# Two softmax attention stages of a decoder: tokens turned behind the scores, attention rows turned back ahead of the maxima, weighted values in a ring of six banks

## The chip, the cores and the metric

One core of a Trainium2 chip runs the whole kernel. The metric is the device time of one execution in microseconds, the median of several runs. The engines are called PE (TensorE), DVE (VectorE), ACT (ScalarE), POOL (GpSimd) and SP (SyncE); each works through its own list of instructions in the order in which it is written, and semaphores tie the lists together.

## What is computed

A decoder of two layers on 32 sequences of 128 tokens with 128 features. Each layer is an attention on itself, a cross attention with softmax, and a feed-forward, each followed by a residual sum and a layer norm. The change touches the two cross attentions:

```python
q, k, v = proj(query, Wq, bq), proj(key, Wk, bk), proj(value, Wv, bv)      # 16 heads of 8
scores = jnp.einsum('bhqd,bhkd->bhqk', q, k) / jnp.sqrt(8.0)
attn = jax.nn.softmax(scores, axis=-1)
out = jnp.einsum('bhqk,bhkd->bhqd', attn, v).transpose(0, 2, 1, 3).reshape(B, S, 128)
x = _layernorm(x + out @ Wo.T + bo)
```

The last feed-forward is a mixture of 8 experts with 2 chosen for each token and a capacity for each expert; the second softmax stage also computes the routing and sends every token's row to its two slots in memory.

## The kernel before

Six stages (L0a, L0x, L0f, L1a, L1x, L1f) each give a program for every engine, cut into steps, and `merged` lists in which order the steps of the stages follow each other; the list is the same on all engines. L0x and L1x are made by `softmax_attention`, and one step of it is called a **slot** here. Slot t works at once on several sequences, at different ages:

- PE (`tensor`): `scores(t)` multiplies keys by queries into four banks (L352) and then subtracts the row maxima by a product with a selector matrix (L357); then, in L1x, `routed` (L411 to L427); `output(t-3)` (L436, L437); `turned(t+3)` transposes the next tokens (L343); `row_scores(t+2)` makes the bf16 scores from which the maxima are taken, two banks (L373), then `max_turned(t+1)` (L389), `project(t+3)` (L381 to L383), the other two banks of row scores, and `weighted(t-1)`, probabilities by values (L399).
- DVE (`vector`): `turn(t-2)` transposes the weighted values out of their bank and takes reciprocals (L662, L664); `maxima(t+2)` of groups 0 and 1 (L655); `turn_back(t-2)` transposes the divided values (L669); `moments(t-3)` (L674 to L678); maxima of groups 2 and 3. In L1x the routing follows: `chosen_first`, `chosen_second` and `placed`, once in four slots each.
- POOL (`gpsimd`): `normalise(t-2)` divides the weighted values (L293), `residual(t-2)` (L302), `spread(t-3)` makes the layer norm's scale and shift from the moments (L307 to L314), `expand(t+3)` spreads the queries over four masks (L287), and in L1x, from slot 13 on, `dispatch` sends one sequence of tokens to its slots by two indirect DMAs (L280).
- ACT (`scalar`): the layer norm of sequence t-4 (L521), four exponentials (L516), and the copies of projections, tokens and maxima out of PSUM.

PSUM has eight banks. Five form a ring for the four key banks and four row banks of a slot, in the order of `turns`; a user waits until the bank's last user has been read (`bank_free`). Of the other three, one holds projections and transposes (`p_pj`), one the weighted values (`p_pv`) and one the output (`p_y`). So `scores(t)` waits, through its fourth bank, for the maxima of group 2 of sequence t+1, which DVE takes in slot t-1.

```python
turns = [(kind, n, g) for t in STEPS for kind, n in (("keys", t), ("rows", t + 2)) if live(n) for g in range(4)]
return pool5[place[kind, n, g] % 5][:, :]
```

Steps of other stages lie between the slots: in `merged`, one step of L0f follows each of L0x's slots 8 to 17 (10 slots) and one step of L1f each of L1x's slots 5 to 12 (8 slots). On POOL each of these steps is one subtraction of a high part (L28).

## Time and profile before

| what | value |
|---|---|
| median of three runs | 1265.55 us (1264.61 to 1268.59) |
| the profiled execution | 1263.84 us |
| its span | 1262.1 us |
| mean granted clock of TensorE | 0.938 of full |
| busy: PE, DVE, ACT, POOL | 85%, 56%, 50%, 46% of the span |
| L0x, 32 slots | first `scores` at 180.16 us, last at 345.17 us |
| L1x, 32 slots | first `scores` at 817.03 us, last at 1005.54 us |

The span is the time from the first to the last instruction; 1.7 us lie around it. Busy shares are means over stages with different limits, so a change inside a slot is read from the timeline of that slot: from where one `scores` starts to where the next starts.

### The profile page before, as it was taken

Reading aid. Unit: us, or ns where it says so; the run is one execution under the profiler, and the core shown is the slowest. Engines: PE = TensorE matmul, PEld = TensorE weight load, DVE = VectorE, ACT = ScalarE, POOL = GpSimd, SP = SyncE. Lnnn points to the kernel's source line nnn. Section 1 sums busy time; section 2 is a strip of 40 time slices with the busy share of each in tenths; the row PEclk is TensorE's granted clock in tenths of the full one; section 3 lists DMA queues with packets and bytes.
Section 4 is the critical chain, followed back from the end, with each engine's and each line's share of the span. In section 5 each row is a group of like instructions: output and inputs, shape, how many; then the busy total and the mean of one; then the engine's idle time right before and its main releaser. Section 6 shows DMA issues by size and latency. Waiting matters only on the chain.

```text
span 1262.1 us, 31873 instructions
## 1 busy us (share of the span) xinstructions
PE 1071.3 (85%) x12052; PEld 831.7 (66%) x12052; DVE 705.9 (56%) x1992; ACT 627.5 (50%) x1467; POOL 585.0 (46%) x1107
## 2 busy tenths in 40 slices
PE   5899989999889999999788988788878722999955
PEld 4788856666668888888656655566555522999942
DVE  2576756887754464455556665578888850211203
ACT  3566636777633333333266676566655511444413
POOL 1444434775520000011357775446777773466643
PEclk9899959999989999999889999999999965999978
DMA  8500003000000000000000000040111104122224
GB/s 259 169 3 2 3 9 109 15 15 15 3 16 1 1 1 1 1 1 1 13 11 2 2 2 2 8 153 24 36 42 38 32 26 78 36 55 36 57 91 134
DMA packets 44826, 47.43 MB, mean 38 GB/s; under 512 B 7466, under 2 KB 37957, under 8 KB 43300
## 3 DMA queue, kind: packets, MB, share of 16 engines
q1 hardware_dynamic: 39092, 38.32, 11.0%
q0 software_dynamic: 4864, 6.08, 1.7%
q8 instruction: 99, 1.62, 0.5%
q10 hardware_dynamic: 720, 0.98, 0.2%
q14 instruction: 51, 0.42, 0.1%
HBM read 25.42 MB, written 21.45 MB: 37 GB/s over the span
## 4 chain that ended last, share of the span: by engine, by line
PE 59%; DVE 17%; issue 10%; ACT 6%; POOL 5%; DMA 2%; ACTq 0%; POOLq 0%; SPq 0%; DVEq 0%
PE bank L35 18%; PE bank L1722 6%; PE bank L352 4%; DVE L1x_nmax L655 4%; DVE L0x_nmax L655 3%; PE bank L1141 3%; PE bank L842 2%; PE bank L1162 2%; PE bank L878 2%; PE bank L373 2%; PE bank L838 2%; POOL slots L280 2%; PE bank L1423 2%; PE bank L1171 1%; ACT L1a_probs L917 1%
## 5 line engine op out<-in xcount | busy, mean ns | idle before, releaser
L1669 POOL DMA_INDIRECT pairs<-L1f_yo,L1f_xg x88 | 87.9, 998 | 75.5 <-DVE L1f_yo L1806 50.4
L35 PE MATMUL bank<-L0f_a_high,L0f_h_high 128*128 128x512 f32 x256 | 102.1, 399 | 3.8 <-DVE L0f_a_low L28 3.8
L1370 POOL TENSOR_TENSOR L0f_vare<-L0f_mv,C_eps 128x4 f32<-128x4 f32 x8 | 2.2, 277 | 217.1 <-DVE L0f_mv L1530 217.1
L655 DVE TENSOR_REDUCE L0x_nmax<-bank 128x4 bf16<-128x512 f32 x128 | 81.3, 677 | 38.3 <-PE bank L373 38.3
L35 PE MATMUL bank<-L0f_a_high,L0f_h_low 128*128 128x512 f32 x256 | 100.6, 393 | 0.0
L35 PE MATMUL bank<-L0f_a_low,L0f_h_high 128*128 128x512 f32 x256 | 100.5, 392 | 0.0
L655 DVE TENSOR_REDUCE L1x_nmax<-bank 128x4 bf16<-128x512 f32 x128 | 81.2, 678 | 26.1 <-PE bank L373 26.1
L516 ACT ACTIVATE L1x_probs<-bank 128x512 f32<-128x512 f32 x128 | 73.0, 603 | 21.7 <-PE bank L357 21.7
L516 ACT ACTIVATE L0x_probs<-bank 128x512 f32<-128x512 f32 x128 | 73.0, 602 | 19.0 <-PE bank L357 18.9
L1722 PEld LDWEIGHTS bank<-L1f_w,L1f_hid 128*120 128x120 f32 x704 | 80.0, 183 | 1.0
L1722 PE MATMUL bank<-L1f_w,L1f_hid 128*120 128x128 f32 x704 | 80.6, 273 | 0.0
L1806 DVE TENSOR_TENSOR L1f_yo<-bank,L1f_xg 120x512 f32<-120x512 f32 (+1 forms) x24 | 15.5, 647 | 105.2 <-PE bank L1722 105.2
L280 POOL DMA_INDIRECT slots<-C_xs,L1r_idx x64 | 64.1, 1002 | 19.4 <-issue 17.1
L917 ACT ACTIVATE L1a_probs<-bank 128x512 f32<-128x512 f32 x128 | 66.3, 610 | 2.4 <-PE bank L842 2.3
L1561 DVE SCALAR_TENSOR_TENSOR L0f_a<-bank,L0f_sh,L0f_gate 128x512 f32<-128x512 f32 x32 | 23.9, 747 | 76.8 <-PE bank L35 40.7
L1237 ACT ACTIVATE L0a_ex<-bank,L0a_lnm 128x256 f32<-128x256 f32 x128 | 50.2, 475 | 22.6 <-PE bank L1141 22.6
L1763 ACT CAST L1f_x_high<-bank 128x480 fp32r<-128x480 f32 (+1 forms) x24 | 12.7, 527 | 94.7 <-PE bank L1698 94.7
L35 PEld LDWEIGHTS bank<-L0f_a_high,L0f_h_high 128*128 128x128 f32 x256 | 48.5, 189 | 16.8 <-DVE L0f_a_low L28 7.2
L780 POOL TENSOR_TENSOR L1a_xs<-C_xs,L1a_sc 128x256 f32<-128x256 f32 x64 | 50.9, 816 | 16.7 <-PE bank L852 16.5
L352 PE MATMUL bank<-L1x_qm,L1x_kT 32*128 32x512 f32 x256 | 37.9, 659 | 23.8 <-DVE L1x_nmax L655 23.8
L1771 ACT ACTIVATE L1f_hid<-bank 128x480 f32<-128x480 f32 (+1 forms) x96 | 51.3, 539 | 12.3 <-PE bank L35 8.8
L1491 ACT ACTIVATE L0f_a<-bank,L0f_sh 128x512 f32<-128x512 f32 x32 | 22.1, 690 | 69.3 <-PE bank L35 69.3
(305 smaller groups left out, 3118.6 us busy)
## 6 DMA issues: line engine op xcount, KB each, us to landing
slots<-L0a_void SPq DMA_DIRECT2D x4, 1340.6 KB, 17.8
L1f_xg<-slots SPq DMA_DIRECT2D x8, 670.3 KB, 6.0
pairs<-L0a_zero SPq DMA_DIRECT2D x4, 1024.0 KB, 18.8
L1f_w<-in_e SPq DMA_DIRECT2D x2, 2048.0 KB, 10.7
L1f_ab<-pairs SPq DMA_DIRECT2D x16, 256.0 KB, 3.7
L0x_c<-in_ctx SPq DMA_DIRECT2D x32, 64.0 KB, 1.9
L1x_c<-in_ctx SPq DMA_DIRECT2D x32, 64.0 KB, 2.2
C_xs<-C_xs SPq DMA_DIRECT2D x32, 64.0 KB, 1.8
```

The costliest lines, as they stand in the source:

```text
L35: mm = pe.matmul(out, w.bitcast(F32R), x.bitcast(F32R), start=start and k == 0, stop=stop and k == 2)
L280: pool.indirect_dma_start(rt.parts[2], bass.IndirectOffsetOnAxis(ap=rt.idx[:, k, n:n + 1], axis=0), core.xs[:, n, k, :], None, bounds_chec ...
L352: pe.matmul(bank_of("keys", t, g), kT[rows, t % 4, :], qm[rows, t % 4, :, :], start=True, stop=False, skip_group_check=True)
L516: act.activation(probs[:, t % 2, 4 * g:4 * g + 4, :], bank_of("keys", t, g), ACT.Exp, scale=float(DK) ** -0.5).then_inc(s_ex, 1)
L655: dve.tensor_reduce(nmax[:, m % 2, 32 * g:32 * g + 4], bank_of("rows", m, g).rearrange("p (h k) -> p h k", k=P), AX_X, ALU.max, negate=Tru ...
L780: pool.tensor_tensor(xs[:, a % 2, k], heads, sc[:, k], ALU.mult).then_inc(s_xs, 1)
L917: act.activation(probs[:, t % 2, 4 * r:4 * r + 4, :], p_st[r][:, :], ACT.Exp, scale=float(2 * DK) ** -0.5).then_inc(s_ex, 1)
L1141: mm = pe.matmul(out, lhs, rhs, start=(part % 2 == 0), stop=(part % 2 == 1), skip_group_check=True)
L1237: ins = act.activation(ex[:, z % 2, r, :], p_z[r][:, 0:2 * P], ACT.Exp, bias=lnm[:, :])
L1669: pool.indirect_dma_start(parts[3], bass.IndirectOffsetOnAxis(ap=at, axis=0), yo[0:TS, e % 2, t, :], None, bounds_check=TOP_K * NB * P - 1 ...
L1722: mm = pe.matmul(p[6 + k % 2][0:TS, t * P:(t + 1) * P], hid[:, k % 2, f, t * TS:(t + 1) * TS], w2_s[:, e, f, :], start=(f == 0), stop=(f = ...
L1771: act.activation(hid[:, k % 2, f, 0:n], p[2 + f][:, 0:n], ACT.Silu).then_inc(s_si, 1)
```

## The change

- On PE the subtraction of the maxima becomes a piece of its own, `less_maxima`. The order in a slot is now: scores, `turned`, `less_maxima`, first row scores, `max_turned`, `project`, then `routed` and `output`, then the second row scores and `weighted`.
- On DVE `turn_back` stands directly behind `turn`, ahead of the first two maxima.
- On ACT `copy_x` stands first in the slot, and the layer norm of t-4 comes behind the first exponential.
- The bank of the weighted values joins the ring: six banks, nine users in a slot (four key banks, four row banks, one of weighted values).
- `max_turned` waits for the copy of the values too, and stage borders wait for the ring's new bank.

```diff
--- before.py
+++ after.py
@@ -182,8 +182,8 @@
     mark = sb("mark", [P, 1]); stats = sb("stats", [P, 2, 6]); mv = sb("mv", [P, 2, 2])
     vare, rstd, neg, nmr = (sb(n, [P, 2, 1]) for n in ("vare", "rstd", "neg", "nmr"))
 
-    p_pj, p_pv, p_y = banks[0:3]
-    pool5 = banks[3:8]
+    p_pj, p_y = banks[0], banks[2]
+    ring = banks[3:8] + banks[1:2]
 
     consts, ready, blank = own("consts_loaded"), own("consts_ready"), own("blanks_ready")
     s_bw = own("bias_projected") if biased else None
@@ -208,20 +208,28 @@
         return core.x(n - lo)
 
 
-    turns = [(kind, n, g) for t in STEPS for kind, n in (("keys", t), ("rows", t + 2)) if live(n) for g in range(4)]
+    turns = [(kind, n, k) for t in STEPS for kind, n, count in (("keys", t, 4), ("rows", t + 2, 4), ("pv", t - 1, 1))
+             if live(n) for k in range(count)]
     place = {one: k for k, one in enumerate(turns)}
 
-    def bank_of(kind, n, g):
-        return pool5[place[kind, n, g] % 5][:, :]
-
-    def bank_free(eng, kind, n, g):
-
-        k = place[kind, n, g] - 5
-        if k >= 0:
-            kind, n, g = turns[k]
-            eng.wait_ge(s_ex if kind == "keys" else s_mx, 4 * n + g + 1)
+    def bank_of(kind, n, k=0):
+        return ring[place[kind, n, k] % 6][:, :]
+
+    def bank_free(eng, kind, n, k=0):
+
+        at = place[kind, n, k] - 6
+        if at >= 0:
+            kind, n, k = turns[at]
+            if kind == "keys":
+                eng.wait_ge(s_ex, 4 * n + k + 1)
+            elif kind == "rows":
+                eng.wait_ge(s_mx, 4 * n + k + 1)
+            else:
+                eng.wait_ge(s_pt, n + 1)
+        elif at + 6 < 5:
+            before.ring_free(eng, at + 6)
         else:
-            before.ring_free(eng, k + 5)
+            before.pv_free(eng)
 
     def sync(sp):
         def load(n):
@@ -344,13 +352,15 @@
 
         def scores(t):
             pe.wait_ge(s_qm, t + 1)
-            pe.wait_ge(s_mc, t + 1)
             for g in range(4):
                 bank_free(pe, "keys", t, g)
             for g in range(4):
                 rows = slice(32 * g, 32 * g + 32)
                 pe.matmul(bank_of("keys", t, g), kT[rows, t % 4, :], qm[rows, t % 4, :, :], start=True, stop=False,
                           skip_group_check=True)
+
+        def less_maxima(t):
+            pe.wait_ge(s_mc, t + 1)
             for j in range(4):
                 for g in range(4):
                     rows = slice(32 * g, 32 * g + 32)
@@ -385,18 +395,17 @@
 
         def max_turned(w):
             pe.wait_ge(s_mx, 4 * w + 4)
+            since(pe, s_v, min(w + 2, lo + NB))
             since(pe, s_mc, w)
             pe.matmul(p_pj[:, 0:P], nmax[:, w % 2, :], idn_b[:, :], start=True, stop=True,
                       skip_group_check=True).then_inc(s_mt, 1)
 
         def weighted(v):
             pe.wait_ge(s_ex, 4 * v + 4)
-            since(pe, s_pt, v)
-            if v == lo:
-                before.pv_free(pe)
+            bank_free(pe, "pv", v)
             for k in range(4):
                 for c in range(4):
-                    mm = pe.matmul(p_pv[32 * c:32 * c + 32, k * P:(k + 1) * P], va[:, v % 6, 4 * c + k, :],
+                    mm = pe.matmul(bank_of("pv", v)[32 * c:32 * c + 32, k * P:(k + 1) * P], va[:, v % 6, 4 * c + k, :],
                                    probs[:, v % 2, 4 * c + k, :], start=True, stop=True)
             mm.then_inc(s_pv, 1)
 
@@ -443,19 +452,17 @@
             if rt and t == lo + 2:
                 pe.wait_ge(rt.consts, 80)
                 pe.wait_ge(rt.ready, rt.n_ready)
-            if rt and t >= lo + 4:
-                routed(t - lo)
-            if live(o):
-                output(o)
             if live(a):
                 turned(a)
+            if live(t):
+                less_maxima(t)
             if a == lo:
                 pe.wait_ge(consts, n_consts)
                 pe.wait_ge(blank, 3)
                 pe.wait_ge(ready, 2)
                 if biased:
                     before.ring_free(pe, 0)
-                    pe.matmul(pool5[0][:, 0:P], bv_w[:, :], wo_s, start=True, stop=True).then_inc(s_bw, 1)
+                    pe.matmul(ring[0][:, 0:P], bv_w[:, :], wo_s, start=True, stop=True).then_inc(s_bw, 1)
             if a == lo + 1:
                 pe.wait_ge(ready, n_ready)
             if live(m):
@@ -466,6 +473,10 @@
                 max_turned(w)
             if live(a):
                 project(a)
+            if rt and t >= lo + 4:
+                routed(t - lo)
+            if live(o):
+                output(o)
             if live(m):
                 row_scores(m, (2, 3))
             if live(v):
@@ -533,13 +544,13 @@
 
         for t in STEPS:
             a, w = t + 3, t + 1
-            if live(t - 4):
-                norm(t - 4)
+            if live(a):
+                copy_x(a)
             if live(t):
                 since(act, s_pv, t - 1)
                 exps(t, 0)
-            if live(a):
-                copy_x(a)
+            if live(t - 4):
+                norm(t - 4)
             if live(t):
                 exps(t, 1)
                 exps(t, 2)
@@ -659,7 +670,7 @@
         def turn(v):
             dve.wait_ge(s_pv, v + 1)
             since(dve, s_ot, v - 1)
-            dve.transpose(pvT[:, v % 2, :, :, :].rearrange("p k b e -> p (k b e)"), p_pv[:, :]).then_inc(s_pt, 1)
+            dve.transpose(pvT[:, v % 2, :, :, :].rearrange("p k b e -> p (k b e)"), bank_of("pv", v)).then_inc(s_pt, 1)
             dve.wait_ge(s_pt, v + 1)
             dve.reciprocal(rden[:, v % 2, :, :], pvT[:, v % 2, :, :, DK]).then_inc(s_rd, 1)
 
@@ -681,14 +692,13 @@
             m, v, o = t + 2, t - 2, t - 3
             if biased and t == lo - 3:
                 dve.wait_ge(s_bw, 1)
-                dve.tensor_tensor(bo_all[:, :], pool5[0][:, 0:P], bo_s[:, :], ALU.add).then_inc(ready, 1)
+                dve.tensor_tensor(bo_all[:, :], ring[0][:, 0:P], bo_s[:, :], ALU.add).then_inc(ready, 1)
             if live(v):
                 turn(v)
+                turn_back(v)
             if live(m):
                 maxima(m, 0)
                 maxima(m, 1)
-            if live(v):
-                turn_back(v)
             if live(o):
                 moments(o)
             if rt and rt.ends_at(t - lo - 8) is not None:
@@ -1878,8 +1888,7 @@
         pe.wait_ge(self.x["ring"], 4 * NB)
 
     def hidden_free(self, pe, m):
-        if m == 1:
-            pe.wait_ge(self.x["pv"], NB)
+        pe.wait_ge(self.x["pv"], NB - 1 + m)
 
     def y_free(self, pe):
         pe.wait_ge(self.x["normed"], NB)
```

PE, one slot of L0x in the middle of the stage, before:

```order
L352 MATMUL bank<-L0x_qm,L0x_kT 128x512 x4
L357 MATMUL bank<-L0x_nmT,L0x_sel 128x128 x16
L436 MATMUL bank<-L0x_w,L0x_oT 128x128
L437 MATMUL bank<-L0x_xb,C_idn 128x128
L343 MATMUL bank<-C_idn,C_xs 128x128
L373 MATMUL bank<-L0x_kT,L0x_qm 128x128 x8
L389 MATMUL bank<-C_idn_b,L0x_nmax 128x128
L381 MATMUL bank<-L0x_xT,L0x_w 128x128
L382 MATMUL bank<-L0x_c,L0x_w 128x128
L383 MATMUL bank<-L0x_w,L0x_c 128x128
L373 MATMUL bank<-L0x_kT,L0x_qm 128x128 x8
L399 MATMUL bank<-L0x_probs,L0x_va 32x128 x16
```

and now (line numbers are those of the changed kernel):

```order
L359 MATMUL bank<-L0x_qm,L0x_kT 128x512 x4
L351 MATMUL bank<-C_idn,C_xs 128x128
L367 MATMUL bank<-L0x_nmT,L0x_sel 128x128 x16
L383 MATMUL bank<-L0x_kT,L0x_qm 128x128 x8
L400 MATMUL bank<-C_idn_b,L0x_nmax 128x128
L391 MATMUL bank<-L0x_xT,L0x_w 128x128
L392 MATMUL bank<-L0x_c,L0x_w 128x128
L393 MATMUL bank<-L0x_w,L0x_c 128x128
L445 MATMUL bank<-L0x_w,L0x_oT 128x128
L446 MATMUL bank<-L0x_xb,C_idn 128x128
L383 MATMUL bank<-L0x_kT,L0x_qm 128x128 x8
L408 MATMUL bank<-L0x_probs,L0x_va 32x128 x16
```

The product with `L0x_oT` and the one behind it (the output) moved from behind the selector's 16 products to behind the projections, and the token transpose (`C_idn`) moved ahead of the selector.

DVE, one slot of L1x without routing steps, before:

```order
L662 STREAM_TRANSPOSE L1x_pvT<-bank 128x512
L664 RECIPROCAL L1x_rden<-L1x_pvT 128x16
L655 TENSOR_REDUCE L1x_nmax<-bank 128x4 x2
L669 STREAM_TRANSPOSE L1x_oT<-L1x_on 128x128
L674 BN_STATS L1x_stats<-bank 128x6
L676 COPY L1x_mark<-L1x_stats 128x1
L678 BN_AGGR L1x_mv<-L1x_stats 128x2
L649 COPY L1r_lg<-bank 128x8
L655 TENSOR_REDUCE L1x_nmax<-bank 128x4 x2
```

and now:

```order
L673 STREAM_TRANSPOSE L1x_pvT<-bank 128x512
L675 RECIPROCAL L1x_rden<-L1x_pvT 128x16
L680 STREAM_TRANSPOSE L1x_oT<-L1x_on 128x128
L666 TENSOR_REDUCE L1x_nmax<-bank 128x4 x2
L685 BN_STATS L1x_stats<-bank 128x6
L687 COPY L1x_mark<-L1x_stats 128x1
L689 BN_AGGR L1x_mv<-L1x_stats 128x2
L660 COPY L1r_lg<-bank 128x8
L666 TENSOR_REDUCE L1x_nmax<-bank 128x4 x2
```

The transpose into `L1x_oT` moved from behind the first two maxima to directly behind the reciprocal, on whose result POOL's `normalise` works in between. POOL's list is the same in both kernels.

## Rows read from the trace of the kernel before

**Rows 1.** The page's chain that ended last, share of the span by engine.

```profile
PE 59%; DVE 17%; issue 10%; ACT 6%; POOL 5%; DMA 2%; ACTq 0%; POOLq 0%; SPq 0%; DVEq 0%
```

**Rows 2.** Windows view, slots 14 to 30 of the second softmax stage: busy us (instructions).

```profile
897.60:1001.60 104.00, 83.62 (x1405) 59.83 (x1405) 89.69 (x285) 60.87 (x176) 78.34 (x145) 0.98 0.13 40
```

**Rows 3.** Timeline of PE, one plain slot (start us, busy us, row, [idle before]).

```profile
326.10 1.14 PE L352 MATMUL bank<-L0x_qm,L0x_kT 32*128 32x512 f32 x8 [0.30 <-DVE L0x_nmax L655]
327.03 0.43 PE L357 MATMUL bank<-L0x_nmT,L0x_sel 32*128 32x128 bf16 x16
327.39 0.49 PE L436 MATMUL bank<-L0x_w,L0x_oT 128*128 128x128 f32 x2
...
327.94 0.27 PE L343 MATMUL bank<-C_idn,C_xs 128*128 128x128 f32 x1
328.26 0.41 PE L373 MATMUL bank<-L0x_kT,L0x_qm 32*128 32x128 bf16 x8
...
329.16 0.39 PE L383 MATMUL bank<-L0x_w,L0x_c 128*128 128x128 f32 x2
...
329.99 1.08 PE L399 MATMUL bank<-L0x_probs,L0x_va 128*32 128x128 f32 x32
331.37 0.71 PE L352 MATMUL bank<-L0x_qm,L0x_kT 32*128 32x512 f32 x4 [0.30 <-DVE L0x_nmax L655]
```

**Rows 4.** Timeline of DVE, the same slot.

```profile
326.46 0.71 DVE L662 STREAM_TRANSPOSE L0x_pvT<-bank 128x512 f32<-128x512 f32 x1
...
328.68 1.29 DVE L655 TENSOR_REDUCE L0x_nmax<-bank 128x4 bf16<-128x512 f32 x2 [1.22 <-PE bank L373]
329.88 0.30 DVE L669 STREAM_TRANSPOSE L0x_oT<-L0x_on 128x128 f32<-128x128 f32 x1
330.11 0.26 DVE L674 BATCH_NORM_STATS2 L0x_stats<-bank 128x6 f32<-128x128 f32 x1
...
330.47 0.17 DVE L678 BATCH_NORM_AGGREGATE L0x_mv<-L0x_stats 128x2 f32<-128x6 f32 x1
330.56 1.26 DVE L655 TENSOR_REDUCE L0x_nmax<-bank 128x4 bf16<-128x512 f32 x2
```

**Rows 5.** Timeline of POOL, the same slot.

```profile
327.57 0.41 POOL L293 TENSOR_TENSOR L0x_on<-L0x_pvT,L0x_rden 128x128 f32<-128x128 f32 x1
...
330.72 0.19 POOL L307 TENSOR_TENSOR L0x_vare<-L0x_mv,C_eps 128x1 f32<-128x1 f32 x1 [2.34 <-DVE L0x_mv L678]
```

**Rows 6.** Timeline of POOL, a slot that also carries a part of the feed-forward.

```profile
267.48 0.19 POOL L307 TENSOR_TENSOR L0x_vare<-L0x_mv,C_eps 128x1 f32<-128x1 f32 x1 [0.93 <-DVE L0x_mv L678]
...
269.77 1.26 POOL L28 TENSOR_TENSOR L0f_h_low<-L0f_a,L0f_h_high 128x512 fp32r<-128x512 f32 x1
271.00 0.40 POOL L293 TENSOR_TENSOR L0x_on<-L0x_pvT,L0x_rden 128x128 f32<-128x128 f32 x1
```

**Rows 7.** Timeline of POOL, a slot of the second stage with token dispatch.

```profile
944.69 1.05 POOL L280 DMA_INDIRECT slots<-C_xs,L1r_idx  x1 [0.17 <-issue]
...
947.03 0.44 POOL L293 TENSOR_TENSOR L1x_on<-L1x_pvT,L1x_rden 128x128 f32<-128x128 f32 x1
```

**Rows 8.** Timeline of DVE, the same slot.

```profile
942.10 0.17 DVE L678 BATCH_NORM_AGGREGATE L1x_mv<-L1x_stats 128x2 f32<-128x6 f32 x1
...
947.50 0.31 DVE L669 STREAM_TRANSPOSE L1x_oT<-L1x_on 128x128 f32<-128x128 f32 x1 [0.37 <-POOL L1x_on L293]
...
948.11 0.17 DVE L678 BATCH_NORM_AGGREGATE L1x_mv<-L1x_stats 128x2 f32<-128x6 f32 x1
```

**Rows 9.** Timeline of DVE, the slot before it, with the placing steps.

```profile
935.07 0.17 DVE L678 BATCH_NORM_AGGREGATE L1x_mv<-L1x_stats 128x2 f32<-128x6 f32 x1
...
939.46 0.72 DVE L662 STREAM_TRANSPOSE L1x_pvT<-bank 128x512 f32<-128x512 f32 x1
```

**Rows 10.** Timeline of PE, a slot that starts late.

```profile
876.82 1.95 PE L352 MATMUL bank<-L1x_qm,L1x_kT 32*128 32x512 f32 x8 [1.67 <-DVE L1x_nmax L655]
```

**Rows 11.** Windows view, 875 to 880 us, the granted clock (PEclk) after the busy times.

```profile
875.00:880.00 5.00, 3.33 (x40) 1.90 (x33) 4.83 (x14) 1.93 (x5) 3.35 (x7) 0.70 0.10 29
```

## The prediction

> **What bounds the kernel now.** I read the page's chain of waits first: 59% of it is PE, 17% DVE, 5% POOL [rows 1], so inside a stage several engines hand the work on. The windows view of L1x's later slots shows none of them full: PE 83.6 us of 104.0, DVE 89.7, POOL 78.3 [rows 2]. What counts is therefore the loop in which a slot waits for the one before, and that is read from timelines of single slots.
>
> A plain slot of L0x lasts 331.37 - 326.10 = 5.27 us [rows 3]. PE idles 0.30 us ahead of `scores`, released by DVE's maxima [rows 3]; DVE idles 1.22 us ahead of its first maxima, released by PE's row scores [rows 4]. So the loop is: PE from `scores` through selector, output, token transpose to the first row scores (2.16 us, and 0.42 us until DVE starts on them), DVE's two maxima, back transpose and moments (1.88 us from 328.68 to 330.56), and 0.81 us from the start of the third maximum to the next `scores`. 2.16 + 0.42 + 1.88 + 0.81 = 5.27.
>
> In the slots with dispatch another loop shows, through POOL. I call the start of the moments' aggregation (L678) the mark. From mark 942.10 POOL makes scale and shift, expands the queries, issues two dispatches, and only then divides the weighted values at 947.03: 4.93 us [rows 7, 8]. DVE waits 0.37 us for that, starts the back transpose at 947.50 and reaches the next mark at 948.11 [rows 8]. 4.93 + 0.47 + 0.61 = 6.01 us, and the slot lasts exactly that.
>
> **The change, part by part.**
>
> *PE's order.* The output's 0.55 us (327.39 to 327.94) leave the way to the first row scores; these then start 0.93 + 0.32 + 0.36 = 1.61 us after `scores` instead of 2.16 [rows 3]. The output itself starts after the projections: 1.61 + 0.90 + about 0.22 for the third projection = 2.73, and ends some 0.72 later, at 3.45. The moments wait for it, and their 0.45 us to the next maximum and the 0.81 to the next `scores` follow [rows 4, 3]: 3.45 + 0.05 + 0.45 + 0.81 = 4.76 us. PE's own work is 5.27 - 0.30 = 4.97 with a wait ahead of the second row scores in it (329.16 to 329.99 is 0.83, some 0.25 more than two such pieces need), so 4.7 to 5.0.
>
> *DVE's order.* `turn_back` behind `turn` puts POOL's division between them: 1.11 us from turn to division in an idle POOL [rows 4, 5], 0.47 to the back transpose [rows 7, 8], 0.23 to the maxima, 1.20 for two, 0.45 for the moments, about 1.2 for the other two maxima (1.26 less the overlap) [rows 4]: 4.66 us. So a plain slot is held by three loops of 4.7 to 4.8. I take 4.82, a gain of 0.45 us; the ends are 0 (PE needs its 5 us and loses the rest to new waits) and 0.6.
>
> *What the same move costs where POOL has other work.* POOL's list is unchanged, and `normalise` stands behind the previous slot's last step. In the old order DVE took two maxima meanwhile; now they stand behind the back transpose, so their 1.20 us enter POOL's loop whole. With a part of the feed-forward on POOL (L28): 3.52 us from 267.48 to the division [rows 6], 0.47, 0.23, 1.20, 0.36 to the mark [rows 4] and 0.25 from mark to the start (330.72 less 330.47) [rows 4, 5] make 6.03 us, against about 5.28 now. With dispatch: 6.01 + 1.20 = 7.21 us. Once in four slots `placed` holds DVE longer: turn 939.46 to mark 942.10 is 2.64 us now [rows 8, 9] and becomes 1.11 + 0.47 + 0.23 + 1.20 + 0.36 = 3.37, so that slot goes from 7.03 (mark 935.07 to 942.10) [rows 8, 9] to 7.76. The mean over four is (3 x 7.21 + 7.76) / 4 = 7.35 us, against 104.0 / 16 = 6.50 [rows 2].
>
> The sum of POOL's loop uses starts only. The first dispatch is shown busy 1.05 us, yet it and the one behind it take 2.34 from start to division [rows 7]. The Trainium skill (Perfetto Trace Analysis, GPSIMD Engine Instruction) says that spans of this engine do not add up and are to be timed from start to start; by the shown spans the sum would be some 0.3 us less for each dispatch slot, 5 us less in all, and the trace agrees with the rule.
>
> *The ring of six, ACT's order, the waits.* The fourth key bank still follows the maxima of group 2 by six places, so `scores` waits for what it did. The row banks wait for the turned values and the exponentials 0 and 1 instead of 0 to 2; `weighted` waits for exponential 2 instead of the turned values. ACT's layer norm between exponentials costs 0.46 us at most and ends before `weighted`. All of it is taken at nothing: PE's other work covers it in a plain slot, and POOL's loop in the others. If that cover went, 0.1 to 0.3 us a slot would show. The new wait of `max_turned` is for a copy made a slot earlier.
>
> **The sum.** Plain slots with maxima in L0x: 16 x -0.45 = -7.2. L0x slots with feed-forward work: 10 x (6.03 - 5.28) = +7.5. L1x, plain at its start: 4 x -0.3 = -1.2 (routing gives PE more). L1x with a weight part on POOL: 8 slots, already longer; no row bounds them but those of L0x, so between 0 and 0.75 each, taken at 0.35: +2.8. Dispatch slots with maxima behind them, 13 to 28: 16 x (7.35 - 6.50) = +13.6; I add nothing for the tail after slot 30, where no maxima are left in the loop. Together +15.5 us: 1263.84 + 15.5 = 1279.3 for an execution like the profiled one. The median of the runs stands 1.7 us over that one, so 1281.
>
> **The rivals.**
>
> *TensorE's clock falls (slower still).* The granted clock was 0.70 between 875 and 880 us [rows 11], where PE had waited 1.67 us and its `scores` then took 1.95 us instead of 1.14 [rows 10, 3]. The change leaves PE some 2.4 us idle in every dispatch slot. 
>
> *The back transpose does not wait (faster).* If POOL's division reached DVE before the row scores did, the two maxima would enter no loop; all 26 slots of L0x would win 0.45 us, the dispatch slots would stay at POOL's 6.01: 1265.5 - 12 = 1254. It decides where POOL has under 0.4 us between expanding and dividing. Rows 7 show 2.34 us there, rows 6 1.23, so this needs the list order not to hold.
>
> *Gain and loss cancel (no change).* If DVE's routing steps, not POOL, set three of four dispatch slots and these grew by 0.3 instead of 0.85, +5 would remain against -4 in L0x: 1266. The wait of 0.37 us in rows 8 speaks against it. That the moves do not reach the program is excluded by its order of instructions.
>
> **How the numbers follow.** A measurement of this kernel tells about 0.3% from no change, 3.8 us. Forecast 0.73, clock 0.14, faster 0.08, cancelling 0.05. The forecast's own ends: the plain slots' gain between 0 and 0.6 a slot (+7, -2), L1x's weight parts (-3, +3), the dispatch price between 0.6 and 1.1 (-4, +4): 1273 to 1291. The range for 8 in 10 is 1271 to 1292. Faster 0.08, same 0.05, slower 0.87.
>
> **What would show it.** In the profile after: plain L0x slots at 4.7 to 4.9 us; L0x slots with L28 on POOL at 6.0; dispatch slots at 7.2 and one in four at 7.8; DVE idle ahead of the back transpose, released by POOL's division, over 1 us in most dispatch slots; `scores` idle some 2 us there. The forecast is wrong if the back transpose shows no such wait, or if slots with POOL work stay at their length.

## The result, and the profile after

| | before | after |
|---|---|---|
| median of 4 runs, same chip | 1267.03 us (1264.61 to 1268.59) | 1282.98 us (1281.68 to 1284.54) |
| ratio | | 1.0128, 95% interval 1.0104 to 1.0152 |
| profiled execution, its span | 1263.84, 1262.1 us | 1283.98, 1281.7 us |
| L0x, first to last `scores` | 180.16 to 345.17: 165.0 us | 173.40 to 334.98: 161.6 us |
| L1x, first to last `scores` | 817.03 to 1005.54: 188.5 us | 805.97 to 1025.02: 219.1 us |
| L1x, slots 0 to 13 | 75.1 us | 81.6 us |
| L1x, the 16 dispatch slots, from the start of slot 13 to that of slot 29 | 103.5 us, 6.47 each | 126.6 us, 7.91 each |

The change costs 16 us by the medians and 19.6 us between the two profiled spans. All of it, and more, lies in L1x: +30.5 us from first to last `scores`. After the last one both kernels take the same time (256.6 and 256.7 us).

The page of the profile after, its busy line of PE, the granted clock in 40 slices, and the chain by engine:

```profile
PE 1077.5 (84%) x12021; PEld 833.6 (65%) x12052; DVE 713.0 (56%) x1992; ACT 616.0 (48%) x1467; POOL 584.8 (46%) x1107
...
PEclk9999979999999999999799999998888865999978
...
PE 60%; issue 11%; DVE 11%; POOL 8%; ACT 6%; DMA 2%; ACTq 0%; POOLq 0%; SPq 0%; DVEq 0%
```

PE's share of the chain is much as before, DVE's went from 17% to 11% and POOL's from 5% to 8% [rows 1]. The clock line dips where before it did not: an 8 in the five slices from 865 to 1025 us, L1x's second part. The same 16 dispatch slots in one window each, before and after (busy us of PE, weight loads, DVE, ACT and POOL, then granted clock, DMA share, GB/s):

```profile
892.15:995.67 103.52, 84.52 (x1413) 60.56 (x1413) 89.59 (x285) 61.81 (x181) 77.45 (x144) 0.98 0.13 40
...
887.54:1014.09 126.55, 100.54 (x1416) 71.75 (x1412) 91.82 (x284) 59.03 (x180) 77.23 (x144) 0.82 0.11 33
```

The engines' work is nearly what it was, PE's busy time apart: 100.5 us against 84.5, at a granted clock of 0.82 instead of 0.98. Line numbers after are moved: `scores` is L359, row scores L383, projections L391 to L393, output L445 and L446, back transpose L680, the mark L689.

**A plain L0x slot**, PE and then DVE:

```profile
306.53 1.14 PE L359 MATMUL bank<-L0x_qm,L0x_kT 32*128 32x512 f32 x8
...
308.10 0.41 PE L383 MATMUL bank<-L0x_kT,L0x_qm 32*128 32x128 bf16 x8
...
309.44 0.46 PE L445 MATMUL bank<-L0x_w,L0x_oT 128*128 128x128 f32 x2
...
311.46 0.71 PE L359 MATMUL bank<-L0x_qm,L0x_kT 32*128 32x512 f32 x4
```

```profile
308.44 0.31 DVE L680 STREAM_TRANSPOSE L0x_oT<-L0x_on 128x128 f32<-128x128 f32 x1 [0.54 <-POOL L0x_on L301]
```

The slot lasts 311.46 - 306.53 = 4.93 us instead of 5.27 [rows 3]. The first row scores start 1.57 us after `scores`, the output 2.91 us after it, and PE has no idle time any more ahead of `scores`. DVE waits 0.54 us for POOL's division.

**An L0x slot with L28 on POOL**, POOL and then DVE:

```profile
264.28 0.19 POOL L315 TENSOR_TENSOR L0x_vare<-L0x_mv,C_eps 128x1 f32<-128x1 f32 x1 [1.67 <-DVE L0x_mv L689]
...
266.58 1.27 POOL L28 TENSOR_TENSOR L0f_h_low<-L0f_a,L0f_h_high 128x512 fp32r<-128x512 f32 x1
267.80 0.41 POOL L301 TENSOR_TENSOR L0x_on<-L0x_pvT,L0x_rden 128x128 f32<-128x128 f32 x1
...
270.29 0.19 POOL L315 TENSOR_TENSOR L0x_vare<-L0x_mv,C_eps 128x1 f32<-128x1 f32 x1 [1.67 <-DVE L0x_mv L689]
```

```profile
268.25 0.31 DVE L680 STREAM_TRANSPOSE L0x_oT<-L0x_on 128x128 f32<-128x128 f32 x1 [1.62 <-POOL L0x_on L301]
```

From the start of scale and shift to the division 3.52 us, as in [rows 6], and from one start to the next 270.29 - 264.28 = 6.01 us. DVE, which did two maxima in this time, waits 1.62 us ahead of the back transpose.

**A dispatch slot without routing behind it**, DVE and then POOL:

```profile
916.04 0.17 DVE L689 BATCH_NORM_AGGREGATE L1x_mv<-L1x_stats 128x2 f32<-128x6 f32 x1
...
918.07 0.72 DVE L673 STREAM_TRANSPOSE L1x_pvT<-bank 128x512 f32<-128x512 f32 x1 [0.61 <-PE bank L408]
...
921.44 0.31 DVE L680 STREAM_TRANSPOSE L1x_oT<-L1x_on 128x128 f32<-128x128 f32 x1 [2.36 <-POOL L1x_on L301]
...
923.24 0.17 DVE L689 BATCH_NORM_AGGREGATE L1x_mv<-L1x_stats 128x2 f32<-128x6 f32 x1
```

```profile
918.63 1.06 POOL L288 DMA_INDIRECT slots<-C_xs,L1r_idx  x1 [0.17 <-issue]
...
920.97 0.43 POOL L301 TENSOR_TENSOR L1x_on<-L1x_pvT,L1x_rden 128x128 f32<-128x128 f32 x1
```

From mark to mark 923.24 - 916.04 = 7.20 us. The division starts 4.93 us after the mark, exactly as in [rows 7, 8], and the back transpose 0.47 us behind it, after 2.36 us of waiting. All 16 back transposes of these slots wait for POOL's division, for 0.5 to 2.8 us; before, two of 16 did, for 0.37 us each. So the loop through POOL, which set few of these slots before, became the longest one.

**The slot before it, with placing on DVE**, PE and then DVE. This is where the sum of the prediction falls short:

```profile
907.93 1.14 PE L359 MATMUL bank<-L1x_qm,L1x_kT 32*128 32x512 f32 x8 [1.02 <-DVE L1x_nmax L666]
...
909.26 0.40 PE L367 MATMUL bank<-L1x_nmT,L1x_sel 32*128 32x128 bf16 x16
911.89 0.61 PE L383 MATMUL bank<-L1x_kT,L1x_qm 32*128 32x128 bf16 x8 [2.22 <-DVE L1x_pvT L673]
...
912.51 0.74 PE L391 MATMUL bank<-L1x_xT,L1x_w 128*128 128x128 f32 x2
...
914.40 0.77 PE L445 MATMUL bank<-L1x_w,L1x_oT 128*128 128x128 f32 x2
914.96 0.63 PE L446 MATMUL bank<-L1x_xb,C_idn 128*128 128x128 f32 x2
...
917.93 0.85 PE L359 MATMUL bank<-L1x_qm,L1x_kT 32*128 32x512 f32 x4
```

```profile
906.64 0.17 DVE L689 BATCH_NORM_AGGREGATE L1x_mv<-L1x_stats 128x2 f32<-128x6 f32 x1
...
911.03 0.72 DVE L673 STREAM_TRANSPOSE L1x_pvT<-bank 128x512 f32<-128x512 f32 x1
...
912.79 1.25 DVE L666 TENSOR_REDUCE L1x_nmax<-bank 128x4 bf16<-128x512 f32 x2
915.64 0.30 DVE L685 BATCH_NORM_STATS2 L1x_stats<-bank 128x6 f32<-128x128 f32 x1 [1.60 <-PE bank L446]
...
916.04 0.17 DVE L689 BATCH_NORM_AGGREGATE L1x_mv<-L1x_stats 128x2 f32<-128x6 f32 x1
```

PE waits 2.22 us in the middle of the slot, ahead of the first row scores. Their second bank held the weighted values that PE had written in the slot before, and the turn that reads them (911.03) stands on DVE behind the 2.7 us of placing. When PE goes on, it is at its half clock (granted clock 0.50 from 912.5 to 916.0 us, against 1.00 from 903.4 to 905.6 in the slot before): the first projection takes 0.74 us instead of 0.44, the output ends at 915.59, and DVE, done with two maxima at 914.04, waits 1.60 us for it. Mark to mark is 916.04 - 906.64 = 9.40 us, where the prediction had 7.76.

### The profile page after: what moved, and what is told of

It is laid out like the page before. It is cut to its first block, busy times and chain, and to the rows that moved or that the text cites. A ratio compares the mean times of both kernels' runs of the same rounds, so it can differ in the third digit from the quotient of the medians.

```text
span 1281.7 us, 31837 instructions
## 1 busy us (share of the span) xinstructions
PE 1077.5 (84%) x12021; PEld 833.6 (65%) x12052; DVE 713.0 (56%) x1992; ACT 616.0 (48%) x1467; POOL 584.8 (46%) x1107
## 4 chain that ended last, share of the span: by engine, by line
PE 60%; issue 11%; DVE 11%; POOL 8%; ACT 6%; DMA 2%; ACTq 0%; POOLq 0%; SPq 0%; DVEq 0%
PE bank L35 18%; PE bank L1732 6%; PE bank L1151 3%; PE bank L359 3%; DVE L1x_nmax L666 2%; PE bank L852 2%; POOL slots L288 2%; PE bank L1172 2%; PE bank L408 2%; PE bank L383 2%; ACT L1a_probs L927 2%; PE bank L1433 2%; PE bank L848 2%; PE bank L1181 1%; PE bank L888 1%
## 5 line engine op out<-in xcount | busy, mean ns | idle before, releaser
L1816 DVE TENSOR_TENSOR L1f_yo<-bank,L1f_xg 120x512 f32<-120x512 f32 (+1 forms) x24 | 15.5, 647 | 105.2 <-PE bank L1732 105.2
L35 PEld LDWEIGHTS bank<-L0f_a_high,L0f_h_low 128*128 128x128 f32 x256 | 48.6, 190 | 10.5
## 6 DMA issues: line engine op xcount, KB each, us to landing
pairs<-L0a_zero SPq DMA_DIRECT2D x4, 1024.0 KB, 18.6
```

What stands on the lines that cost most here:

```text
L35: mm = pe.matmul(out, w.bitcast(F32R), x.bitcast(F32R), start=start and k == 0, stop=stop and k == 2)
```

## The experiments

Twelve kernels; none leaves out any of the computation. They ran on three chips, four kernels on each, beside the kernel before, which spread from 1250 to 1274 us there in 13 to 19 runs; so their intervals are up to three times as wide as that of the change. For a reading finer than that I use the slots of each profiled execution. The starts of `scores` give this table (us; dispatch is the mean of the 16 slots from the start of slot 13 to that of slot 29 of L1x, with the granted clock in them; plain and L28 are L0x's slots):

| kernel | ratio to before (95%) | L0x | plain | L28 | dispatch | clock |
|---|---|---|---|---|---|---|
| before | 1 | 165.0 | 5.27 | 5.3 | 6.47 | 0.98 |
| the change | 1.0128 (1.0104 to 1.0152) | 161.6 | 4.93 | 6.0 | 7.91 | 0.82 |
| old DVE order | 1.0034 (1.0000 to 1.0069) | 152.4 | 4.93 | 4.9 to 5.9 | 7.36 | 0.87 |
| only DVE's order | 1.0205 (1.0138 to 1.0272) | 165.4 | 5.07 | 6.0 | 7.38 | 0.88 |
| own bank | 1.0366 (1.0310 to 1.0421) | 181.5 | 5.64 | 6.0 | 7.49 | 0.91 |
| dispatch ahead | 1.0142 (1.0067 to 1.0217) | 161.1 | 4.93 | 6.0 | 7.62 | 0.83 |
| new L0x, L1x of before | 0.9895 (0.9858 to 0.9932) | 153.8 | 4.93 | 4.9 to 5.7 | 6.47 | 0.98 |
| routing behind turn | 1.0060 (1.0021 to 1.0098) | 161.0 | 4.93 | 6.0 | 7.13 | 0.96 |
| the same, old DVE order | 0.9805 (0.9731 to 0.9879) | 153.7 | 4.93 | 4.9 to 5.7 | 6.32 | 0.97 |
| output ahead of rows | 1.0539 (1.0460 to 1.0617) | 202.3 | 6.65 | 6.65 | 7.81 | 0.87 |
| routing behind turn, old DVE order, dispatch ahead | 0.9789 (0.9720 to 0.9858) | 153.7 | 4.93 | 4.9 to 5.7 | 5.97 | 1.00 |
| only PE's order | 1.0204 (1.0128 to 1.0280) | 176.4 | 5.68 | 5.7 | 6.65 | 0.95 |
| only the ring | 0.9942 (0.9899 to 0.9985) | 158.4 | 5.17 | 5.2 to 5.7 | 6.69 | 0.98 |
| routing behind turn in before | 1.0010 (0.9960 to 1.0060) | 165.5 | 5.27 | 5.3 | 6.54 | 0.95 |

The L0x column holds one more difference than the slots in it. At the start of a stage with five banks the first two slots take 14.5 to 15.8 us together at a granted clock of 0.50 to 0.58 in four of five executions (before, own bank, only PE's order, routing behind turn in before); with six banks they take 8.7 to 9.3 us at 0.95 to 1.00 in all nine. L1x shows the same: its second slot lasts 7.5 to 8.4 us in five of six executions with five banks, and at most 4.6 in all eight with six. So some 4 to 6 us of a stage's length go with the number of banks. Why is not shown; with five banks PE has a wait for the first exponential ahead of the row scores there (0.3 to 0.8 us), with six it has none.

### One part undone: DVE's order

```diff
             if live(v):
                 turn(v)
-                turn_back(v)
             if live(m):
                 maxima(m, 0)
                 maxima(m, 1)
+            if live(v):
+                turn_back(v)
```

> The changed kernel with one part undone: on DVE the back transpose stands behind the first two maxima again; PE's order, ACT's order and the ring of six stay. Theory A (the two maxima, 1.20 us, sit in POOL's loop only because of DVE's order): L1x's dispatch slots fall from 7.91 us to 6.5 or less (16 x 1.4 = 22 us), the ten L0x slots with L28 on POOL from 6.0 to about 5.3 (7 us), the L1x slots with a weight part lose about 3; plain L0x slots stay near 4.9. 1283 - 32 = 1251, between 1245 and 1258. Rival B (the late output on PE, with the moments behind it, sets the slots, or the ring does): the dispatch slots stay over 7.3 and the time over 1272.

Measured 1.0034: better than the change, but some 20 us short of theory A. L0x did what it says (L28 slots from 6.0 to at most 5.9, half of them at 4.93; plain slots as long as in the change, so DVE's new order gives them nothing there). The dispatch slots stayed at 7.36, so B holds there too: something that is not DVE's order costs 0.9 us a slot. PE and then DVE of such a slot:

```profile
877.74 1.14 PE L359 MATMUL bank<-L1x_qm,L1x_kT 32*128 32x512 f32 x8
...
881.34 0.41 PE L383 MATMUL bank<-L1x_kT,L1x_qm 32*128 32x128 bf16 x8 [1.86 <-DVE L1x_pvT L673]
...
881.74 0.71 PE L391 MATMUL bank<-L1x_xT,L1x_w 128*128 128x128 f32 x2
...
884.16 0.64 PE L446 MATMUL bank<-L1x_xb,C_idn 128*128 128x128 f32 x2
```

```profile
880.47 0.72 DVE L673 STREAM_TRANSPOSE L1x_pvT<-bank 128x512 f32<-128x512 f32 x1
...
884.84 0.30 DVE L685 BATCH_NORM_STATS2 L1x_stats<-bank 128x6 f32<-128x128 f32 x1 [1.57 <-PE bank L446]
```

The row scores wait 1.86 us for the turn, the projection behind them runs at the half clock (0.71 us), and the moments wait 1.57 us for the output. Eleven such waits, 19.3 us in all, stand in the 16 slots; in the kernel of the change there are twelve, 18.6 us.

### One part alone: DVE's order

The same move in the kernel before.

> The kernel before with one part of the change alone: the back transpose right behind the turn on DVE. Theory A: POOL's loop of 7.2 us appears in the dispatch slots and 6.0 in the L28 slots as in the changed kernel, and no plain slot gains, since PE still does the output ahead of its row scores: 1267 + 23 + 7 + 3 = 1300, between 1288 and 1306. Rival B: PE's order or the ring is what costs, so this alone stays within 1262 to 1275.

Measured 1.0205, some 26 us, within the wide interval a little under theory A. The dispatch slots have a mean of 7.38 us, where the prediction had worked out 7.35 for just this loop, and the L28 slots 6.0. From mark to mark a slot with placing lasts 7.70 or 7.71 us (forecast 7.76), most others 7.20 (forecast 7.21). The plain slots were expected unchanged and became 0.2 us shorter; why is not shown.

### The weighted values in a bank of their own again

```diff
-    p_pj, p_y = banks[0], banks[2]
-    ring = banks[3:8] + banks[1:2]
+    p_pj, p_pv, p_y = banks[0:3]
+    ring = banks[3:8]
...
-            bank_free(pe, "pv", v)
+            since(pe, s_pt, v)
```

> The changed kernel without the ring of six: weighted values keep a bank of their own, scores go round five, all orders stay as changed. Theory A2: in slots with placed on DVE, the row scores on PE wait mid-slot (2.2 us) for the turn, since row bank 1 follows the weighted values of two slots back; without the ring this wait goes, with it some of the half clock behind it: dispatch slots 7.91 to about 7.4, 1283 - 8 = 1275, between 1270 and 1279. Rival: row banks then wait for exponentials 0 to 2 and for nothing less in all, so it stays at 1283 or gets slower, up to 1290, mainly in plain L0x slots.

The wait for the turn went, and the dispatch slots came down from 7.91 to 7.49, as expected; from mark to mark those with placing last 7.70 us (7.86 once) in place of 9.40. The total lies outside both forecasts: the plain slots and the starts of both stages got longer, far beyond the rival's 7 us. PE in three places of L0x:

```profile
268.24 0.41 PE L375 MATMUL bank<-L0x_kT,L0x_qm 32*128 32x128 bf16 x8 [0.83 <-ACT L0x_probs L521]
...
271.69 1.14 PE L351 MATMUL bank<-L0x_qm,L0x_kT 32*128 32x512 f32 x8 [0.36 <-DVE L0x_nmax L660]
...
274.25 0.41 PE L375 MATMUL bank<-L0x_kT,L0x_qm 32*128 32x128 bf16 x8 [0.83 <-ACT L0x_probs L521]
```

The row scores now wait for the first exponential, 0.83 us here, since in a ring of five their second bank follows the first key bank of the same slot. The prediction had taken the ring at nothing; here it carries 0.7 us of each plain slot. The run with PE's order alone shows it too (below).

### The dispatches ahead of scale and shift on POOL

```diff
+            if rt:
+                for n in range(NB):
...
+                        dispatch(n)
             if live(t - 3):
                 spread(t - 3)
             if live(t + 3):
                 expand(t + 3)
-            if rt:
...
```

> The changed kernel with POOL's list in another order: both dispatches stand right behind the residual, ahead of scale and shift, so POOL issues them while DVE does the back transpose, the two maxima and the moments. Theory A (one chain division, back transpose, maxima, moments, scale and shift, expanding, dispatches, division): 2.34 us of dispatch leave the chain, which falls from 7.2 to about 4.9, so something else (DVE's or PE's own work) sets the dispatch slots at about 6: 16 x 1.9 = 30 us, 1253, between 1248 and 1262; L0x does not change. Rival C (PE at half clock is what sets L1x's slots, or POOL is full): under 8 us are won, over 1275.

The dispatch slots came to 7.62, not 6: theory A as the only cause is wrong for the changed kernel. In time (1.0142) the run can't be told from the change, which is what rival C had. With POOL's loop shortened, the wait of the row scores simply grew, in the slots with placing from 2.22 to 2.70 us (PE):

```profile
909.55 0.61 PE L383 MATMUL bank<-L1x_kT,L1x_qm 32*128 32x128 bf16 x8 [2.70 <-DVE L1x_pvT L673]
```

### The new function for L0x, the old one for L1x

L0x is made by the changed function with the old DVE order, L1x by the function of the kernel before, under another name.

```diff
-    l1x = softmax_attention(core, "L1x", "left",
+    l1x = softmax_attention_b(core, "L1x", "left",
```

> L0x runs the changed functions with the old DVE order, as in the run before with that order; L1x runs the function of the kernel before in all parts (PE's, ACT's and DVE's order, five banks). Theory D (what the change costs in L1x is made there, by the row scores' wait for the turn and by the late output; L0x only gains): L0x first to last scores 152 us against 165, L1x 188 as in before, together some 12 us faster than before, 1252 to 1257 where before is 1266. Rival (the gain of L0x is given back later, or is only a shift of the clock): within 4 us of before.

Measured 0.9895, some 13 us faster: the rival is out. L0x takes 153.8 us in place of 165.0, of which 5.4 us are the first two slots, which are not at half clock here. The dispatch slots of L1x are back at 6.47, at a clock of 0.98. From here the theory has two parts: POOL's loop with the maxima in it, and (D) the row scores' wait for a turn behind DVE's routing, with the output behind the row scores.

### The routing behind the turn

```diff
             if live(v):
                 turn(v)
+            if rt and rt.ends_at(t - lo - 7) is not None:
+                chosen_first(rt.ends_at(t - lo - 7))
...
+            if live(v):
                 turn_back(v)
...
-            if rt and rt.ends_at(t - lo - 6) is not None:
-                chosen_first(rt.ends_at(t - lo - 6))
...
```

> The changed kernel, with DVE's routing tail of a slot (first choice, second choice, placing) moved behind the next slot's turn, ahead of its back transpose. Theory D: PE's row scores no longer wait 1.2 to 2.2 us for a turn that stands behind that tail, and the tail fills DVE's wait for the division; what remains is POOL's loop, 7.2 us: dispatch slots 7.91 to 7.2 to 7.4, 1283 - 10 = 1273, between 1268 and 1277. Rival (POOL's loop or DVE's own work decides in every slot already): less than 4 us, over 1279.

`chosen_second` and `placed` move in the same way. Not one wait of the row scores for the turn is left, the clock is at 0.96, and the slots go round in 6.87, 7.19, 7.19, 7.52: POOL's loop of 7.2, bare. Measured 1.0060, some 9 us under the change by the ratios; the slots won 12.4 us.

### The same, with DVE's old order

The edit above, and `turn_back` behind the first two maxima as in the first run.

> The changed kernel with DVE's old order (back transpose behind two maxima), and its routing tail behind the next slot's turn. Neither POOL's loop with the maxima in it nor the row scores' wait for the turn is left: dispatch slots 7.36 to between 6.0 and 6.6, about 14 us under the run with the old order alone, so 4 to 10 us faster than before (1257 to 1263 where before is 1266). Rival (the tail now holds up the maxima as much as it held up the turn): dispatch slots stay over 7, no faster than before.

Measured 0.9805, some 25 us faster than before and better than expected. DVE and PE in a slot with the second choice:

```profile
903.86 0.70 DVE L673 STREAM_TRANSPOSE L1x_pvT<-bank 128x512 f32<-128x512 f32 x1
...
905.03 0.19 DVE L622 SCALAR_TENSOR_TENSOR L1r_far<-L1r_eq,L1r_io 128x32 f32<-128x32 f32 x1
...
905.81 1.28 DVE L666 TENSOR_REDUCE L1x_nmax<-bank 128x4 bf16<-128x512 f32 x2
907.92 0.31 DVE L680 STREAM_TRANSPOSE L1x_oT<-L1x_on 128x128 f32<-128x128 f32 x1 [0.82 <-POOL L1x_on L301]
```

```profile
903.49 1.14 PE L359 MATMUL bank<-L1x_qm,L1x_kT 32*128 32x512 f32 x8 [0.77 <-DVE L1x_nmax L666]
...
905.06 0.40 PE L383 MATMUL bank<-L1x_kT,L1x_qm 32*128 32x128 bf16 x8
...
909.81 0.71 PE L359 MATMUL bank<-L1x_qm,L1x_kT 32*128 32x512 f32 x4 [0.92 <-DVE L1x_nmax L666]
```

The turn starts at 903.86, right behind the maxima; the row scores follow their selectors (905.06) without a wait; the routing lies in the time in which DVE used to wait for row scores. The back transpose still waits 0.82 us for POOL.

### The output ahead of the row scores

> The changed kernel with DVE's old order, and PE's routing and output ahead of the first row scores again (behind the selectors), ring and ACT's order as changed. If the late output is what turns the row scores' wait for the turn into a longer slot (moments wait for the output, which waits behind the row scores), the dispatch slots fall from 7.36 to about 6.5 though the row scores still wait for the turn; L0x's plain slots go from 4.93 back to about 5.3: 14 us less and 9 more, near the time of before or 2 to 5 us under it. Rival (the row scores' wait alone decides): dispatch slots stay at 7.2 or more, 8 to 12 us slower than before.

```diff
             if live(t):
                 less_maxima(t)
+            if rt and t >= lo + 4:
+                routed(t - lo)
+            if live(o):
+                output(o)
```

A miss: 1.0539, L0x's slots at 6.65. PE shows another wait than the one that I was after:

```profile
268.44 0.40 PE L367 MATMUL bank<-L0x_nmT,L0x_sel 32*128 32x128 bf16 x16
270.02 0.46 PE L445 MATMUL bank<-L0x_w,L0x_oT 128*128 128x128 f32 x2 [1.18 <-ACT C_xs L532]
```

The output waits 1.18 us for ACT's layer norm, which the change put behind the first exponential, and this behind the selectors. So the place of the output and ACT's order belong together, and the run says nothing of the late output in L1x. With the change's ACT order no run separates the output's lateness from the wait ahead of the row scores; the two runs with one part alone (below) do so with the old one.

### Dispatches ahead, with both waits gone

The kernel of 0.9805 with the edit on POOL that put the dispatches ahead of scale and shift.

> The run with the old DVE order and routing behind the turn, with both dispatches moved ahead of scale and shift on POOL as well. In that run the back transpose still waits 0.8 to 1.1 us for POOL's division in most dispatch slots of 6.0 us, so now POOL's loop is what is left: if the dispatches leave it, these slots fall from 6.3 to 5.7 to 5.9 (DVE's own work is near 5.7 in the mean), 6 to 9 us under that run, ratio to before 0.973 to 0.977. Rival (POOL needs its time anyway: 5.2 us of work a slot, and scale and shift now wait for the dispatches): no gain, ratio 0.98 or more.

The dispatch slots fell from 6.32 to 5.97, with the clock at 1.00; the same move had won 0.29 us a slot while the row scores still waited. In time the two best kernels can't be told apart (0.9789 and 0.9805, each plus or minus 0.007), and the expected ratio was just missed: one slot in four reaches 5.29, but another stays at 6.6.

### PE's order alone, and the ring alone

The first keeps five banks and the old order on ACT and DVE, the second has the ring's part of the change's diff and nothing else; in the first:

```diff
             if live(t):
                 scores(t)
...
-            if live(o):
-                output(o)
             if live(a):
                 turned(a)
+            if live(t):
+                less_maxima(t)
...
                 project(a)
+            if rt and t >= lo + 4:
+                routed(t - lo)
+            if live(o):
+                output(o)
```

> The kernel before with PE's new order alone: token transpose and selectors, row scores, projections, then routing and output; five banks, ACT's and DVE's old order. Row banks in a ring of five wait for exponentials 0 to 2 of the same slot: as in the run with its own bank, PE waits some 0.8 us ahead of the row scores. Plain L0x slots 5.5 to 5.7 (+0.3), L1x slots about as long as before or longer: 8 to 20 us slower than before. Rival (the exponentials come early enough with ACT's old order): plain slots 4.9, and 5 to 10 us faster.

> The kernel before with the ring of six alone, all orders old. Plain slots of L0x stay at 5.27, since the row scores there wait for nothing of the ring. In L1x the row scores now wait for the turn behind DVE's routing; the output is ahead of them and so is not late. If that wait counts by itself, L1x's dispatch slots grow by 0.3 to 0.6 (5 to 10 us slower in all); if it only counts with the late output behind it, the time stays within 4 us of before. I take the second.

PE's order alone: plain slots 5.68 as expected, and 26 us slower in all, more than the 8 to 20 that were expected. Part of it lies in two slots at half clock at L1x's start (6.18 and 8.42 us against 4.67 and 4.72); L0x's start has two such slots in both kernels. The ring alone: expected within 4 us, measured 0.9942, some 7 us faster, with plain slots 0.1 us shorter and L0x's first two 5.5 us shorter. Its row scores do wait for the turn, 8 times and 11.0 us in the 16 slots, but the output is already done, the clock stays at 0.98, and the slots grow by 0.22 us only. PE's order alone has the late output and no wait for the turn, and they grow by 0.18. With both, ACT's new order and DVE's old one, they grow by 0.89. That is more than 0.18 and 0.22 together: the cost is in the combination. ACT's order was never run alone, so its share in that is not shown.

### The routing behind the turn in the kernel before

The kernel before with that one edit on DVE.

> The kernel before with DVE's routing tail behind the next slot's turn, nothing else. Here the row scores do not wait for the turn, so only POOL's start of the division moves forward: the slot with placing (7.03 from mark to mark) and the one with the first choice fall towards POOL's 6.0; mean of the dispatch slots 6.47 to 6.1 or 6.2, 4 to 6 us faster than before, ratio 0.995 to 0.997. Rival (the tail now holds up the maxima, and with them the scores): 0 to 5 us slower.

Measured 1.0010, the dispatch slots at 6.54: the rival's side, though the interval (0.9960 to 1.0060) reaches into the forecast. From mark to mark a slot with placing still lasts 7.1 us. The move paid in the two kernels in which PE's row scores waited for the turn, and not in this one.

## Why the prediction was right, and where its terms were not

The direction and the main mechanism held: with the back transpose ahead of them, the two maxima stand in POOL's loop, and the run with DVE's order alone shows this loop at the length that was worked out. The size (+15.5 forecast, +16 measured by the medians) held by luck; the terms are less good than their sum:

- **Plain L0x slots**: forecast 4.82, measured 4.93, a PE without idle time. 16 x 0.11 = 1.8 us too much gain. Of the two orders named as its source only PE's, with the ring and ACT's order, gives it: with DVE's old order the slots last 4.93 us too. The profiled execution of before also has two slots of 6.87 and 7.59 us at L0x's start, at the half clock. Against 4.60 and 4.66 in the run with DVE's order alone they hold 5.2 us; without them L0x's +0.3 forecast stands against 161.6 - (165.0 - 5.2) = +1.8 measured. The prediction has no term for them, though they come with the five banks in all but one of these executions.
- **L28 slots**: forecast 6.03, measured 6.01 to 6.06.
- **Start of L0x**: forecast 0, measured 6.8 us earlier. That goes with the clock of the one execution: 0.87 between 40 and 80 us and 0.62 between 160 and 200 us before, 1.00 and 0.82 after. Two kernels whose L0x and all ahead of it are the same in both started it at 169.9 and 176.6 us (routing behind turn with the old DVE order, without and with the dispatches ahead).
- **Dispatch slots**: forecast +13.6, measured +23.0. The step that was mis-sized is above all the slot with placing, taken at 7.76 us from mark to mark and measured at 9.40. The slot with the first choice falls short in the same way: its row scores wait 1.9 us, and it lasts 7.58, 8.23, 8.72 and 8.05 us where 7.21 was forecast. "The ring of six [...] All of it is taken at nothing" failed: row scores wait for the turn, and the turn stands behind the routing. POOL's loop itself was right: 7.2 in the other half of these slots, 7.38 as a mean with DVE's order alone (7.35 forecast). Both runs without the wait (DVE's order alone, own bank) have the slot with placing at 7.7.
- **L1x slots with a weight part**: forecast +2.8, measured +8.3 (slots 5 to 12, 58.6 against 50.3 us), most of it in two of them, 10.62 and 11.00 us where before had 7.34 and 7.71. With the routing behind the turn these two last 6.85 and 7.43 us, so they too are the turn's place behind the routing.
- **The rest of L1x**: the first five slots won 1.8 us (1.2 forecast), the two after slot 29 lost 1.1 (0 forecast).
- **The clock rival** was given 0.14 and judged by PE's spare time at full clock, "so a short fall is hidden". It holds in part: 0.82 against 0.98 in the dispatch slots. A fall is hidden while PE waits for POOL ahead of `scores`, as in the run with DVE's order alone (clock 0.88, slots 7.38 as worked out at full clock). It is not hidden when it follows an idle time ahead of the row scores, because the output and so the moments are behind them. In the placing slot above the row scores to the output's end take 3.70 us; in the slot before, at full clock, they take 2.20 (903.37 to 905.57). The 1.5 us of difference is nearly the whole excess of 1.64.

Of its signs, "over 1 us in most dispatch slots" was true of 7 of the 16 waits of the back transpose, and the "2 us" of idle time ahead of `scores` came to 0.7 to 1.5 us in seven of them: much of PE's wait had moved ahead of the row scores. The ends given for the range add up to 1272 and 1295, not to 1273 and 1291; and 3.75 us in the clock rival's sum stands in no row.

The range held because misses of opposite sign met: an earlier start, which as far as the runs show the change did not cause, two slots less at half clock, and a dearer L1x (+30.5 us against +15.2).

## What to carry to other kernels

Before a producer's buffer joins a ring, ask what stands on the consumer's engine ahead of the read that frees it: here 2 to 3 us of routing, for which no row scores had waited. An instruction moved ahead of others on an in-order engine is paid at the slowest source of its input, so the same move won 0.2 us in the plain slots of the kernel before, nothing in those of the changed one, and lost 0.6 to 1.1 where POOL was loaded; making it only where the input is early was not tried. Parts of a change should be tried in pairs as well as alone: here the ring and PE's order each cost 0.2 us a dispatch slot and together, with ACT's order, 0.9. PE's order alone made the plain slots 5.68 us, with the ring and ACT's order they were 4.93, and with the routing moved behind the turn as well, and the back transpose left where it was, the kernel beat the one before by 2%.

## What was not expected of the hardware

Some small DVE instructions of the routing last three to five times as long in one place as in another. DVE and POOL in the slot with placing of the kernel of the change:

```profile
908.30 0.20 DVE L643 TENSOR_REDUCE L1r_part<-L1r_both 128x8 f32<-128x32 bf16 x1
908.53 0.55 DVE L644 TENSOR_TENSOR L1r_seen<-L1r_seen,L1r_part 128x8 f32<-128x8 f32 x1
```

```profile
908.03 1.04 POOL L295 TENSOR_TENSOR L1x_qm<-L1x_q,L1x_grow 128x512 f32<-128x512 f32 x1
```

The sum at 908.53 has two inputs in SBUF, 8 elements a partition, and takes 0.55 us: it ends at 909.08, when POOL's expanding of the queries ends (909.07). The reduction ahead of it, with one input, lies in the same time and takes 0.20 us. With the routing behind the turn and DVE's old order this sum takes 275 ns in the mean and not 443, and the costliest of its kind (L622) 317 and not 644; with the routing behind the turn DVE was busy 84.8 us in the dispatch slots in place of 91.8, with the same instructions. The Trainium skill (SBUF — State Buffer, Who interferes with whom) says that a DVE instruction with two SBUF inputs and a GpSimd instruction that reads SBUF exclude each other for their whole length. The trace agrees, by the two ends that meet; that the 7 us are all of this kind is not shown.

TensorE's granted clock went to its lower level (1.2 GHz) behind waits of 1.86 to 2.70 us in the middle of a slot, and in the three changed kernels with the routing behind the turn, which lack those waits, its mean over the dispatch slots was 0.96 to 1.00. Waits ahead of `scores` also went with falls (0.88 with DVE's order alone), so the runs do not show that the place of the wait matters to the clock, only that it matters to the time.
